# Graph layer with attention, mixing and mixture of experts: message stage in groups of 128 edges in place of 256

### What is the reference?

```python
def _L0_gnn_ref(h, src, dst, W_lin, b_lin, W_gat, attn_l, attn_r, gat_bias):
    h = h @ W_lin + b_lin
    h_in = h
    feat = (h @ W_gat).reshape(N, NUM_HEADS, OUT_DIM)          # 8 heads of 32
    el = jnp.sum(feat * attn_l, axis=-1)
    er = jnp.sum(feat * attn_r, axis=-1)
    e = jax.nn.leaky_relu(el[src] + er[dst], 0.2)
    m = jax.ops.segment_max(e, dst, num_segments=N)
    e = jnp.exp(e - m[dst])
    s = jax.ops.segment_sum(e, dst, num_segments=N)
    a = e / s[dst]
    msg = feat[src] * a[:, :, None]
    out = jax.ops.segment_sum(msg, dst, num_segments=N)
    ...
    return h_in + jax.nn.leaky_relu(out + gat_bias, 0.01)

xn = _layernorm(x)
x = x + _L0_gnn_ref(xn, src, dst, ...) + _L0_mix_ref(xn, ...)  # mixing over all nodes
x = x + _L0_ffn_ref(_layernorm(x), ...)    # one shared and two of eight routed experts per node
```

### Which lines change?

The number of 128-edge parts per group, `GJ`, goes from 2 to 1. A group then has 128 edges: its record load, one gather, one one-hot, one weighting over 128x256, one product into PSUM and one add to the sums. By the constants that are derived from it, the table grows from 440 to 832 groups (100000 // 128 + 49, made a multiple of eight) and its padded length from 512 to 896, so that the loop has 104 iterations in place of 55. The code of the stage is the same.

```diff
--- before.py
+++ after.py
@@ -50,7 +50,7 @@
 STEPS = STRIP // COLS
 assert STEPS * COLS == STRIP and STEPS % 2 == 0
 GATHERED = 28
-GJ = 2
+GJ = 1
 GE = GJ * P
 NG = E // GE + NT
 NG += -NG % 8
```

### What does the profiler show before the change?

One profiled execution on the slowest core, in us unless ns is written; L12 is line 12 of the kernel. 1 busy time (PEld: TensorE's weight loads), 2 busy tenths in 40 slices (PEclk: granted clock), 3 DMA queues, 4 the chain that ended last, 5 costly groups with the idle time before them and its releaser, 6 DMA issues. The chain is left out here.

```text
span 3973.7 us, 59507 instructions
## 1 busy us (share of the span) xinstructions
PE 2850.0 (72%) x11724; PEld 1811.5 (46%) x11725; DVE 1894.9 (48%) x3949; ACT 707.5 (18%) x2323; POOL 2007.2 (51%) x2164
## 2 busy tenths in 40 slices
PE   4478799930005666666666659817999999999996
PEld 3257444410003434343434336604666676666664
DVE  4369666639506555555555544522333333333331
ACT  2223122200000000000000002302332222222221
POOL 1478777765006777777777752354000333333332
PEclk8899799965556676667676655958999999999998
DMA  4200000001003333333333372364111121212123
GB/s 146 51 3 2 3 3 3 3 11 38 16 25 86 104 104 104 102 104 105 104 104 105 104 82 75 120 147 99 51 48 48 35 34 32 34 32 33 33 33 83
DMA packets 238560, 243.16 MB, mean 61 GB/s; under 512 B 126807, under 2 KB 203175, under 8 KB 237606
## 3 DMA queue, kind: packets, MB, share of 16 engines
q0 software_dynamic: 82800, 152.14, 16.8%
q1 hardware_dynamic: 135766, 72.86, 6.7%
q10 hardware_dynamic: 19968, 17.86, 2.1%
HBM read 195.23 MB, written 53.86 MB: 63 GB/s over the span
## 5 line engine op out<-in xcount | busy, mean ns | idle before, releaser
L1162 PE MATMUL pSum<-group_weighted,group_onehot 128*128 128x264 f32 x1760 | 754.2, 583 | 631.7 <-DVE group_weighted L1133 418.1
L1097 POOL DMA_INDIRECT group_feat<-feat_rows,group_records x880 | 883.5, 1004 | 309.7 <-issue 255.2
L1162 PEld LDWEIGHTS pSum<-group_weighted,group_onehot 128*128 128x128 f32 x1760 | 451.4, 278 | 934.2 <-issue 854.8
L1692 PE MATMUL pY<-w_down,hiddenT 128*128 x2464 | 559.1, 380 | 71.8 <-ACT hiddenT L1648 71.4
L531 POOL DMA_INDIRECT gathered_el<-el_rows,gather_index x476 | 520.0, 1092 | 159.3 <-issue 136.5
L1676 PE MATMUL pH<-w_up,tokensT 128*128 x1232 | 581.9, 595 | 0.5 <-issue 0.5
L1692 PEld LDWEIGHTS pY<-w_down,hiddenT 128*128 128x128 f32 x2464 | 467.8, 190 | 203.4 <-issue 147.3
L1648 ACT ACTIVATE hiddenT<-pG,b_up 128x128 f32<-128x128 f32 x1232 | 334.3, 383 | 771.3 <-PE pG L1684 771.1
L1550 POOL DMA_INDIRECT sum_rows<-result,sum_index x105 | 167.9, 1599 | 440.6 <-DVE result L1604 419.5
L1589 DVE COPY hidden<-pH 128x512 f32<-128x512 f32 x308 | 212.8, 691 | 361.5 <-PE pH L1676 361.5
L1133 DVE TENSOR_TENSOR group_weighted<-group_feat,group_records 128x512 f32<-128x512 f32 x440 | 303.0, 689 | 156.5 <-DMA group_feat<-feat_rows,group_records 154.8
(11 more groups left out here) (345 smaller groups left out, 3049.5 us busy)
## 6 DMA issues: line engine op xcount, KB each, us to landing
group_feat<-feat_rows,group_records POOLq DMA_INDIRECT x880, 2.8
w_up<-in_L_ffn_W1p ACTq DMA_DIRECT2D x8, 1024.0 KB, 11.5
w_down<-in_L_ffn_W2p ACTq DMA_DIRECT2D x8, 1024.0 KB, 14.4
gathered_el<-el_rows,gather_index POOLq DMA_INDIRECT x476, 2.3
group_records<-edge_rows SPq DMA_DIRECT2D x440, 10.0 KB, 1.8
tokens<-x2n_rows SPq DMA_DIRECT2D x49, 128.0 KB, 2.1
out<-sum_rows POOLq DMA_DIRECT2D x5, 1250.0 KB, 13.4
xn<-in_x SPq DMA_DIRECT2D x4, 1536.0 KB
```

Source lines behind the costliest of these rows:

```text
L1097: pool.indirect_dma_start(feat[:, u, j, :], None, k.feat_d[:, :], IndexOn(ap=rec[:, u, at:at + 1].bitcast(I32), axis=0)).then_inc(feat_in[ ...
L1162: last = nc.tensor.matmul(ps[u][:, 0:GF], oh[:, u, j, :], wt[:, u, j, :], start=j == 0, stop=j == GJ - 1)
L1692: last = nc.tensor.matmul(py[b][:, 0:D], ht[:, b, c * P:(c + 1) * P], w2[:, ds(e, 1), c, :], start=c == 0, stop=c == FK - 1)
```

### How fast was the old version?

| | before |
|---|---|
| time, median of 3 runs (lowest, highest) | 3957.94 us (3942.18, 3971.58) |
| span of the profiled execution | 3973.7 us |
| instructions | 59507 |
| VectorE busy | 1894.9 us (48%) |
| GpSimd busy | 2007.2 us (51%) |
| TensorE busy | 2850.0 us (72%) |

### What was expected?

VectorE and its exchange with TensorE were to bound the message stage: 832 groups at 1.6 us make 1,330 us against 1,170, +150 us with a little hidden by buffers, so 4,105 us, range 4,000 to 4,185.

### What happened to the run time?

The edit cost 7.7% of the run time.

| | before | after |
|---|---|---|
| time, median (lowest, highest) of 4 runs each | 3964.76 us (3942.18, 4002.32) | 4256.11 us (4239.03, 4281.39) |
| ratio, with its 95% interval | 1 | 1.0765 (1.0704 to 1.0825) |
| span of the profiled execution | 3973.7 us | 4270.8 us |
| start of the first gather to start of the last add to the sums | 1209.9 to 2387.2, 1,177 us | 1209.2 to 2677.8, 1,469 us |

The kernel is 7.65% slower, and nearly all of it lies in the message stage: 1,469 - 1,177 = 292 us of the span's 297 us.

The account below looks back on a forecast made before the run.

Parts of the forecast that it names:

- VectorE takes over as the limit: Message stage: the limit moves from GpSimd's gathers, 1.33 us each, to VectorE and its exchange with TensorE.
- The waits for TensorE: VectorE's adds wait for TensorE's product in the message stage: about 2.0 us per loop turn, 0.25 us per group.
- The turn: At each turn of the message loop, now 104, the last add waits for TensorE, about 0.8 us exposed.
- The gap ahead of the one-hot: VectorE's idle time before each one-hot: 0.36 us on average, mostly on top of some 1.1 us busy per group.
- The sum: Message stage: 1.35 to 1.4 us of VectorE plus 0.25 us of waits, 1.6 us per group, 1,330 us for 832.
- The product's length: TensorE's product for one 128-edge group takes about half of the 2.12 us before.
- The strongest way to the other side: TensorE's answers hide fully, VectorE keeps up with the gathers, near 3,895 us; faster by over 1% was given 0.09.
- The 64 us: GpSimd's gathers in the message stage: 48 fewer at 1.33 us each would save 64 us if they stayed the limit.

### Why was the prediction wrong?

The prediction had the direction and the mechanism, a stage that passes from GpSimd to VectorE and its exchange with TensorE. It gave 4,105 us, at most 4,185; 4,256 us were measured, twice the loss that was forecast. The step that failed is the gap ahead of VectorE's one-hot: the sum had 0.36 us per group for it, and 0.48 us were measured.

**The main cause of the measured outcome.** With groups of 128 edges VectorE sets the pace of the stage. It adds each group's product right after it has weighed the next group, and this weighing is too short to hide TensorE's product, 1.24 us at a granted clock of 0.50 (1.2 GHz). With the product shortened alone, by bf16 operands (one matmul of 0.40 us), the kernel took 3,960 us, 1.0025 of the time before, with all the doubled adds, loads and loop turns in place; the stage fell from 1,469 to 1,184 us, against 1,177 us before the change. With the adds put one group later it took 3,994 us. With half the loop turns it took 4,141 us, so the turns alone are not it. So the loss of 292 us in the stage is, on balance, nearly all exposure to TensorE; what the runs gave back overlaps and is not to be added up.

**VectorE takes over as the limit: right.** Its waits for gathered features fell from 154.8 to 3.3 us, and GpSimd came to wait 432.6 us for records. One-hot, weighting and add were forecast at 0.31, 0.42 and 0.42 us and measured 0.305, 0.420 and 0.427 us.

**The waits for TensorE: right in size, in part by luck.** 0.25 us per group was forecast, and 223.1 / 832 = 0.27 us was measured. The turn came as forecast, 0.82 us for 0.8 us. After the second group of an iteration the wait was 0.54 us for a forecast of 0.8 us, and further on three adds waited 0.25 to 0.28 us each, a little more than forecast; these two misses cancel.

**The gap ahead of the one-hot: the step that failed.** It was taken from the kernel before as a mean of 0.36 us per group, and with the work of VectorE it was to make 1.35 to 1.4 us. Measured are 396.4 / 832 = 0.48 us, and with 1.15 us of work, less 0.13 us of overlap, 1.50 us; with 0.36 us the same sum is 1.38 us. The 0.12 us are 100 us for 832 groups, most of the 139 us by which the stage was longer than the 1,330 us of the forecast.

Two things differ from the kernel before. Inside an iteration the one-hot behind an add that has waited for TensorE comes 0.52 us after it, behind one that has not 0.27 to 0.31 us; so such a wait costs its own length and some 0.22 us more. After the change three of the eight one-hots of an iteration stand behind such an add; before it was about one group in five (87 of 421 between 1,240 and 2,360 us). And ahead of the second one-hot of an iteration there is a gap of 0.45 us, where before there was none. With the product in bf16, when only the last add of an iteration waited, the gap was 332.2 / 832 = 0.40 us, so 0.08 of the 0.48 us goes with the waits inside the iteration.

**The sum: rounded the wrong way.** Its terms of 1.35 to 1.4 and 0.25 us make 1.6 to 1.65 us per group, and the lower end was used, with a little taken off for buffers. Measured are 1,469 / 832 = 1.77 us. Against 1.38 + 0.25 us the lower end is 0.03 us short, 25 us for 832 groups. Nothing shows that buffers hid any of it: the waits lie in VectorE's own order of work.

**The product's length: too short, and not for the clock.** The forecast took half of a 2.12 us product of four matmul records, 1.06 us; after the change a product of two took 1.24 us. The granted clock was 0.50 over that product of four and throughout the stage after, so the clock is not what this term missed: at that level two matmuls alone took more than half of what four behind each other took. The clock itself the forecast did not see. Before, such products of four took 2.12 us at 0.50 and 1.15 us at 1.00, and the change put the whole stage at 0.50; that the forecast started from one at 0.50 was luck.

**What the low clock costs.** This was shown by extra matmuls that nobody reads: they lifted the granted clock of the stage from 0.50 to 0.91, the product took 0.71 us, and the changed kernel took 4,031 us in place of 4,256 us, though TensorE did more. In the kernel before, the same extra matmuls per 128 edges lifted the clock from 0.67 to 0.94 and gained 0.5%. The Trainium skill, on the page "TensorE: Matmul & The Clock Gate", in Part 1 on the HAM clock gate, has that "the default state is throttled, and activity releases the throttle"; the two runs with added matmuls agree, 0.50 to 0.91 and 0.67 to 0.94.

**What stays open.** Why the clock fell with the change was not isolated. With the adds one group later the same products ran at 0.68, so pace and clock went together. It may be that a stage which waits for TensorE issues to it more slowly, gets a lower clock, and so waits more; that is argued, not shown. How much of the 292 us is the first cause and how much this return was not separated. Nor was it tested why a one-hot comes later behind an add that has waited: with the extra matmuls 187 adds that show no wait, but began mostly some 0.02 us later than the others, had the gap of 0.52 us behind them too.

**The strongest way to the other side: did not come.** It had TensorE's answers fully hidden and the gathers as the limit, near 3,895 us. With the product shortened by bf16 the answers were nearly hidden (34.9 us of waits), and even then VectorE's eight groups took 11.34 us, more than eight gathers, which follow each other every 1.26 us in the trace of before (10.1 us). The 64 us that the forecast gave to fewer gathers did not show, as VectorE's groups and not the gathers set the pace.

### What carries over to other kernels?

When a tile is halved, list which costs halve with it and which stay per tile: here the add, the gap behind it and the turn of the loop stayed, and the product, at one clock, fell only from 2.12 to 1.24 us. An engine that consumes another's answer right after one short piece of work of its own should leave more pieces between them; one more group between weighing and adding gave back 1,469 - 1,220 = 249 us. And where the path runs through TensorE, take a matmul's duration from a group of the same number of matmuls, and look up the granted clock of that stretch.

### What did the runs show of the hardware that was not expected?

Work added to TensorE made a kernel 5% faster: two matmuls of 248 bf16 columns per group, which nobody reads, lifted the granted clock of the stage from 0.50 to 0.91. The gap between an add and the next one-hot inside an iteration was of two kinds after the change, 0.22 to 0.35 us behind adds that had not waited and 0.51 to 0.54 us behind adds that had, with 302 of each between 1,240 and 2,660 us and none in between. And GpSimd's gathers were shorter on average, 963 ns in place of 1,004 ns, in the kernel before with these matmuls added, and 971 ns with the change alone; why was not tested.
